# Propagation matmuls interleaved by column group, and six staging places for the compact tables

**Profiler page.** One profiled execution on the slowest core, in us unless ns is written; L12 is line 12 of the kernel. 1 busy time (PEld: TensorE's weight loads), 2 busy tenths in 40 slices (PEclk: granted clock), 3 DMA queues, 4 the chain that ended last, 5 costly groups with the idle time before them and its releaser, 6 DMA issues.

```text
span 4321.9 us, 65678 instructions
## 1 busy us (share of the span) xinstructions
PE 3892.8 (90%) x15882; PEld 2441.2 (56%) x15883; DVE 2567.3 (59%) x6324; ACT 2214.5 (51%) x3662; POOL 2128.6 (49%) x1582
## 2 busy tenths in 40 slices
PE   5999999999978888899999999999995556997888
PEld 2555555555556666688888888888882112322322
DVE  6555555555556667699999999999993111001111
ACT  4776767676634455566767667676762222000000
POOL 0025555555348888888888888888881000000000
PEclk9999999999978888899999999999998778998899
DMA  8952222222122222222223233222227998566643
GB/s 307 385 196 34 34 34 35 34 35 33 32 41 34 34 35 35 36 49 48 49 49 49 50 48 50 48 50 48 50 46 293 419 411 360 204 234 267 243 187 120
DMA packets 293089, 512.62 MB, mean 119 GB/s; under 512 B 153192, under 2 KB 228585, under 8 KB 275129
## 3 DMA queue, kind: packets, MB, share of 16 engines
q1 hardware_dynamic: 132232, 323.63, 21.4%
q0 software_dynamic: 137984, 39.44, 12.3%
q10 hardware_dynamic: 22832, 149.10, 8.3%
HBM read 360.07 MB, written 151.93 MB: 118 GB/s over the span
## 4 chain that ended last, share of the span: by engine, by line
PE 41%; DVE 24%; issue 14%; DMA 11%; POOL 9%; DVEq 2%; ACT 0%; POOLq 0%; SPq 0%; ACTq 0%
PE ps L654 26%; PE ps L724 12%; DMA adj_c<-prod 8%; DVE kept L997 7%; POOL both L418 5%; DVE kept L1007 4%; POOL kept L428 3%; DVE prod L898 2%; DVE kept L993 2%; DMA both<-kept 1%; PE ps L758 1%; DMA big<-adj_c 1%; DVEq L898 1%; DVE kept L1016 1%; DVE kept L980 1%
## 5 line engine op out<-in xcount | busy, mean ns | idle before, releaser
L654 PE MATMUL ps<-prod,big 128*128 128x238 f32 (+1 forms) x9408 | 2517.2, 426 | 89.8 <-DVE prod L898 82.6
L654 PEld LDWEIGHTS ps<-prod,big 128*128 128x128 f32 x9408 | 1803.7, 195 | 715.7 <-issue 511.1
L418 POOL DMA_INDIRECT both<-kept x784 | 1277.1, 1629 | 801.4 <-DMA both<-big 260.9
L505 ACT ACTIVATE big<-big 128x1024 f32<-128x1024 f32 (+1 forms) x392 | 581.5, 1483 | 871.3 <-PE ps L654 817.5
L428 POOL DMA_INDIRECT kept<-feat_dram,kept x784 | 846.7, 1080 | 341.8 <-issue 170.2
L500 ACT ACTIVATE big<-iota_b,kept 128x256 f32<-128x256 f32 (+1 forms) x1568 | 830.4, 600 | 0.0
L697 PE MATMUL ps<-w2mix,kept 65*128 65x384 f32 x1568 | 565.3, 503 | 29.3 <-ACT kept L540 19.1
L1007 DVE TENSOR_REDUCE kept<-kept 128x80 f32<-128x1280 f32 x392 | 561.8, 1473 | 0.0
L898 DVE SCALAR_TENSOR_TENSOR prod<-iota_a,kept,attr 128x416 f32<-128x416 f32 x784 | 475.7, 648 | 29.4 <-DMA attr<-in_ea 10.2
L724 PE MATMUL ps<-big,zring 128*32 128x512 f32 (+1 forms) x1120 | 367.9, 558 | 39.3 <-DMA big<-adj_c 21.8
L997 DVE TENSOR_TENSOR kept<-ps,kept 128x384 f32<-128x384 f32 x784 | 396.1, 546 | 0.0
(11 more groups left out here) (146 smaller groups left out, 1776.2 us busy)
## 6 DMA issues: line engine op xcount, KB each, us to landing
both<-big ACTq DMA_DIRECT2D x40, 2000.0 KB, 7.7
big<-both SPq DMA_DIRECT2D x50, 1600.0 KB, 10.5
big<-adj_c SPq DMA_DIRECT2D x48, 1600.0 KB, 8.7
big<-adj_w SPq DMA_DIRECT2D x32, 1600.0 KB, 8.5
kept<-keys_dram SPq DMA_DIRECT2D x392, 128.0 KB
adj_c<-prod ACTq DMA_DIRECT2D x50, 800.0 KB, 12.8
adj_w<-kept ACTq DMA_DIRECT2D x32, 800.0 KB, 14.4
kept<-in_wT SPq DMA_DIRECT2D x196, 128.0 KB
```

The lines of the kernel that those rows point to most:

```text
L418: pool.indirect_dma_start(both, bass.IndirectOffsetOnAxis(ap=sc_idx[:, 2 * d + j:2 * d + j + 1], axis=0), sc_val[:, d, j, :], None, bounds ...
L505: act.activation(onehot[:, q, :, 0:wide], dist2[:, :, 0:wide], ACT.Relu, scale=-1.0, bias=1.0).then_inc(s_oh[n], 1)
L654: mm = pe.matmul(part_sums(n, part, width), onehot[:, q, k, part * P:(part + 1) * P], prod[:, q, k, 0:HI[n] * width], start=False, stop=Fa ...
```

**Timings so far.**

| | before |
|---|---|
| time, median of 3 (lowest to highest) | 4319.28 us (4316.44 to 4327.35) |
| the profiled execution: its time / its span | 4323.96 us / 4321.9 us |
| PE busy | 3892.8 us (90%) |
| L724 matmuls (rounds 1 to 5), share of the chain | 12% |
| store `adj_c<-prod`, share of the chain | 8% |
| load `big<-adj_c`, share of the chain | 1% |

**Task.**

```python
# layer 2: norm = deg_inv_sqrt[row] * edge_weight * deg_inv_sqrt[col]
for _ in range(3):
    msg = norm[:, None] * out[row]
    agg = jax.ops.segment_sum(msg, col, num_segments=3125)
    out = jnp.clip(agg * 0.9 + 0.1 * y, 0.0, 1.0)
...
# layer 3: the same graph with weights 1 and self loops
for i in range(3):
    msg = wn[:, None] * z[src]
    z = jax.ops.segment_sum(msg, dst, num_segments=3125)
    z = jax.nn.relu(z)
    z = _batchnorm(z, gammas[i], betas[i])
```

**Change tried.** In rounds 1 to 5 blocks are taken two at a time (three at a time for the nine kept ones), with the loop over the seven banks outermost: neighbouring matmuls write the same bank on different partition groups. In round 0 the staging buffers from which halves are stored to HBM grow from two to six per table; they lie in `kept` blocks not yet filled, and the last eight halves of `adj_c` use two places in `prod` as before.

```diff
+WSTAGE, CSTAGE = 6, 6
+TO_PROD = 2 * (RING + KEPT - 4)
+def c_slot(j):
+    if j < TO_PROD:
+        return j % CSTAGE, j // CSTAGE
+    return CSTAGE + j % 2, (j - TO_PROD) // 2
...
-        stage_c = prod_all[:, 0:2 * HALF].rearrange("p (t n) -> p t n", t=2)
-        stage_w = kept[:, KEPT - 1, :].rearrange("p (t n) -> p t n", t=2)
+        stages = kept[:, :, :].rearrange("p k (t n) -> p (k t) n", t=2)
+        stage_w = stages[:, 0:WSTAGE, :]
+        stage_c = [stages[:, 2 * KEPT - 8 + t, :] for t in range(CSTAGE)]
+        stage_c += [prod_all[:, t * HALF:(t + 1) * HALF] for t in range(2)]
...
-                def block_times_z(m, values):
-                    pe.wait_ge(s_zr, r * 7 + (m // 4 + 1))
-                    g = 32 * (m % 4)
+                def blocks_times_z(blocks):
+                    pe.wait_ge(s_zr, r * 7 + (blocks[-1][0] // 4 + 1))
                     for n, (c0, w) in enumerate(NCOL):
-                        mm = pe.matmul(ps[g:g + 32, n, 0:w], zring[:, m % 8, :], values[:, c0:c0 + w],
-                                       start=(m < 4), stop=(m >= NA - 4), skip_group_check=True)
-                    mm.then_inc(s_mm, 1)
+                        for m, values in blocks:
+                            g = 32 * (m % 4)
+                            mm = pe.matmul(ps[g:g + 32, n, 0:w], zring[:, m % 8, :], values[:, c0:c0 + w],
+                                           start=(m < 4), stop=(m >= NA - 4), skip_group_check=True)
+                            if n == len(NCOL) - 1:
+                                mm.then_inc(s_mm, 1)
...
-                for i in range(RING // 2):
-                    ring_block(i)
+                for i in range(0, RING // 2, 2):
+                    ring_blocks(i)
...
-                for c in range(KEPT):
-                    block_times_z(RING // 2 + c, kept[:, c, :])
-                for i in range(RING // 2, RING):
-                    ring_block(i)
+                for c in range(0, KEPT, 3):
+                    blocks_times_z([(RING // 2 + c + k, kept[:, c + k, :]) for k in range(3)])
+                for i in range(RING // 2, RING, 2):
+                    ring_blocks(i)
...
             for j in range(2 * NA):
-                t = j % 2
+                t, before = c_slot(j)
                 dve.wait_ge(s_ld[j % 4], 16 * (j // 4 + 1))
-                if j >= 2:
-                    dve.wait_ge(s_cout[t], 16 * (j // 2))
-                V.tensor_copy(stage_c[:, t, :],
+                if before:
+                    dve.wait_ge(s_cout[t], 16 * before)
+                V.tensor_copy(stage_c[t],
```

More of the change, by code:

```diff
@@ L43 @@
 BEHIND = 3
+WSTAGE, CSTAGE = 6, 6
[4 more added lines that the diff above has]
+    return CSTAGE + j % 2, (j - TO_PROD) // 2
+C_STORED = [sum(c_slot(j)[0] == t for j in range(2 * NA)) for t in range(CSTAGE + 2)]
+W_STORED = [len(range(t, 2 * RING, WSTAGE)) for t in range(WSTAGE)]
 ORDER0 = [*range(RING // 2), *range(RING // 2 + KEPT, NA), *range(RING // 2, RING // 2 + KEPT)]
@@ L248, in gnn_program @@
         s_ccp = sem("c_half_copied")
-        s_wout = [sem(f"w_half{q}_stored") for q in range(2)]
-        s_cout = [sem(f"c_half{q}_stored") for q in range(2)]
+        s_wout = [sem(f"w_half{q}_stored") for q in range(WSTAGE)]
+        s_cout = [sem(f"c_half{q}_stored") for q in range(CSTAGE + 2)]
         s_aggc = sem("agg_copied")
@@ L355, in _ @@
             sp.wait_ge(s_ccp, 2 * NA)
-            for t in range(2):
-                sp.wait_ge(s_wout[t], 16 * RING)
+            for t in range(WSTAGE):
+                sp.wait_ge(s_wout[t], 16 * W_STORED[t])
             def load_round(r, adj):
@@ L370, in _ @@
             load_round(2, adj_w)
-            for t in range(2):
-                sp.wait_ge(s_cout[t], 16 * NA)
+            for t in range(CSTAGE + 2):
+                sp.wait_ge(s_cout[t], 16 * C_STORED[t])
             sp.wait_ge(s_mm, 2 * NA + RING // 2 + KEPT)
@@ L561, in _ @@
             for j in range(2 * NA):
-                i, half, t = j // 2, j % 2, j % 2
+                i, half = j // 2, j % 2
                 m = ORDER0[i]
                 act.wait_ge(s_ld[j % 4], 16 * (j // 4 + 1))
[L565 to L569, removed]
+                if i < RING:
+                    t = j % WSTAGE
+                    if j >= WSTAGE:
+                        act.wait_ge(s_wout[t], 16 * (j // WSTAGE))
+                    w_to = stage_w[:, t, :]
+                else:
+                    if j < 2 * RING + WSTAGE:
+                        act.wait_ge(s_wout[j - 2 * RING], 16 * W_STORED[j - 2 * RING])
+                    if j - 2 * RING >= 2 * KEPT - 8:
+                        t = j - 2 * RING - (2 * KEPT - 8)
+                        if t < CSTAGE:
+                            act.wait_ge(s_cout[t], 16 * C_STORED[t])
+                    w_to = stages[:, j - 2 * RING, :]
                 act.activation(w_to, big[:, j % 4, :].rearrange("p (n o) -> p n o", o=2)[:, :, 1],
@@ L574, in _ @@
                     act.dma_start(adj_w[m * P:(m + 1) * P, half * HALF:(half + 1) * HALF],
-                                  stage_w[:, t, :]).then_inc(s_wout[t], 16)
+                                  w_to).then_inc(s_wout[t], 16)
                 act.wait_ge(s_ccp, j + 1)
+                c_at = c_slot(j)[0]
                 act.dma_start(adj_c[m * P:(m + 1) * P, half * HALF:(half + 1) * HALF],
-                              stage_c[:, t, :]).then_inc(s_cout[t], 16)
+                              stage_c[c_at]).then_inc(s_cout[c_at], 16)
                 if half and i % 4 == 3:
@@ L594, in copy_sums @@
                     act.activation(aggT[:, c0:c0 + w], ps[:, n, 0:w], ACT.Copy).then_inc(s_agga, 1)
-            for t in range(2):
-                act.wait_ge(s_cout[t], 16 * NA)
+            for t in range(CSTAGE, CSTAGE + 2):
+                act.wait_ge(s_cout[t], 16 * C_STORED[t])
             copy_sums(0)
@@ L717, in spmm_round, with ring_blocks @@
                 pe.wait_ge(s_z, r + 1)
-                def block_times_z(m, values):
-                    pe.wait_ge(s_zr, r * 7 + (m // 4 + 1))
-                    g = 32 * (m % 4)
+                def blocks_times_z(blocks):
+                    pe.wait_ge(s_zr, r * 7 + (blocks[-1][0] // 4 + 1))
                     for n, (c0, w) in enumerate(NCOL):
-                        mm = pe.matmul(ps[g:g + 32, n, 0:w], zring[:, m % 8, :], values[:, c0:c0 + w],
-                                       start=(m < 4), stop=(m >= NA - 4), skip_group_check=True)
-                    mm.then_inc(s_mm, 1)
[L728 to L731, removed]
-                for i in range(RING // 2):
-                    ring_block(i)
+                        for m, values in blocks:
[4 more added lines that the diff above has]
+                                mm.then_inc(s_mm, 1)
+                def ring_blocks(first_i):
+                    blocks = []
+                    for i in (first_i, first_i + 1):
+                        pe.wait_ge(s_blk[i % 4], (r - 1) * (RING // 4 * 16) + (i // 4 + 1) * 16)
+                        blocks.append((i if i < RING // 2 else i + KEPT, big[:, i % 4, :]))
+                    blocks_times_z(blocks)
+                for i in range(0, RING // 2, 2):
+                    ring_blocks(i)
                 if norm:
@@ L1057, in _ @@
             for j in range(2 * NA):
-                t = j % 2
+                t, before = c_slot(j)
                 dve.wait_ge(s_ld[j % 4], 16 * (j // 4 + 1))
-                if j >= 2:
-                    dve.wait_ge(s_cout[t], 16 * (j // 2))
-                V.tensor_copy(stage_c[:, t, :],
+                if before:
+                    dve.wait_ge(s_cout[t], 16 * before)
+                V.tensor_copy(stage_c[t],
                               big[:, j % 4, :].rearrange("p (n o) -> p n o", o=2)[:, :, 0]).then_inc(s_ccp, 1)
-            for t in range(2):
-                dve.wait_ge(s_cout[t], 16 * NA)
+            for t in range(CSTAGE, CSTAGE + 2):
+                dve.wait_ge(s_cout[t], 16 * C_STORED[t])
             dve.wait_ge(s_half, NA)
```

**Estimate beforehand.** Rounds 1 to 5 were taken as bound by PE, round 0 by DMA. From 4319 us, 170 saved in five rounds and 5 in round 0 gave about 4144 us, range 4095 to 4200.

**Effect.** New time over old: 0.9612, so faster.

| | before | after |
|---|---|---|
| time, median (lowest to highest) | 4323.32 us (4316.44 to 4332.3) | 4155.74 us (4152.83 to 4157.7) |
| ratio to before | | 0.9612, 95% interval 0.96 to 0.9624 |
| span of the profiled execution | 4321.9 us | 4154.5 us |
| matmuls of rounds 1 to 5, share of the chain | 12% | 6% |

What follows compares the result with a forecast made beforehand.

Steps and rivals of the forecast that it cites:

- PE's own need in a round: Rounds 1 to 5: interleaved pairs and triples take about 5.2 us each, PE needing 57 us a round instead of 108.
- what the loads take back: Rounds 1 to 5: at 430 GB/s a pair loads in 7.6 us; a round comes to 69 to 75 us.
- The main cause: Rounds 1 to 5: column groups run in parallel, only instruction order keeps them apart; five rounds save about 170 us.
- The feared other side: Matmuls of two column groups into the same bank don't overlap: 5.4 us a block, 4450 us; slower given 0.04.
- The load of the kept blocks: Round 2's 38.9 us wait for adj_c: loads start earlier with PE, saving survives, less some 8 us where round 3 starts.
- Round 0: Bound by DMA, share 1.01 at 417 GB/s; more staging places cut no bytes; 5 us gain taken.

**Why the prediction was right, and where its sizes were off.**

The forecast was 4144 us, between 4095 and 4200; measured were 4155.7. Way and size came out, with the saving 168 us where 175 were forecast. In part that is luck: PE's own need in a round was priced 3 us too high, and what the loads take back 5 to 11 us too low, so that two errors of opposite sign partly cancel (both below).

**The main cause.** The kernel became faster because matmuls of neighbouring blocks now run side by side on different column groups of TensorE. The forecast took this from the trace of before, where the last matmuls of a block overlapped the first of the next. It holds: the step stays 0.43 us, but with two weight loads in it, and three for the kept blocks, and the matmuls of round 1 took 76.8 us instead of 110.8. With both blocks of a pair in one column group, and order, waits and loads as in the change, the kernel took 4441.1 us, 285 more than with the change and 2.6% more than before. With the new order of the matmuls alone, without the new staging, it took 4159.4 us. The Trainium skill, "TensorEngine Tiling (Array Packing)", section "Key Properties", states that different tiles can execute their weight loads and matmuls in parallel. The trace agrees: two and three loads to a step of 0.43 us.

**The feared other side**, that two column groups can't write one bank at the same time, would have given 4450 us. It did not occur: both matmuls of a step write the same bank, and the step is no longer. The Trainium skill, "PSUM — Partial Sum Buffer", section "PSUM bank collisions raise a hardware error", cites the rule that different column tiles may access one bank at the same time; the trace agrees, 0.43 us a step as before.

**What a round needs of PE** was put at 57 us. With the ring's loads cut to 32 of 3200 columns (the matmuls read whatever lies in the buffers; a single run) the matmuls of round 1 took 54.1 us. The sum had priced a pair at twelve steps, 5.2 us. Where data lie ready, the overlap into the next pair makes it ten (4.33 us). It is the overlap that the forecast itself had read at a block's end, fourteen instructions in ten steps, and then left out for pairs.

**What the loads take back** is the term that was mis-sized. The forecast had a round at 69 to 75 us of matmuls, 12 to 18 above the 57 of PE itself, and 33 to 39 us saved in each, 170 in all. Round 1 took 76.8 us, and the five rounds saved 32.4, 28.3, 35.0, 32.4 and 32.6, in all 160.7 us. The waits for loads, with what follows from them, take 22.7 us of round 1 (76.8 against 54.1 almost without these loads). Some 14 us of that PE stands idle (busy in 61.7 of 76 us). The rest, by the trace, is a slower restart and the overlap from pair to pair that is lost where the next pair isn't there; how much each takes was not measured apart.

The ring has four buffers, and both blocks of a pair come free only at its end. So it works like two buffers: in the change the first such wait lasts from the issue of two loads at 3654.9 until they have landed, 10.1 us later, longer than the single pair that PE still has. The forecast had priced these two loads by the rate alone, 7.6 us. With half the bytes the landing took 5.9 us and the matmuls of the round still 65.0. That four buffers freed one by one, or more of them, would help is not shown; no run changed the ring.

After the two long waits of round 1 (6.7 and 6.4 us) PE starts at 0.86 us a step, twice the 0.43 of its full clock; after a pause of 1.1 us (3717.8) it does not. The mean granted clock over the round's matmuls, pauses included, is 0.88, before 0.99. The matmuls that turn the sums took longer too after round 1, 8.8 us at a granted clock of 0.68 against 7.1 at 0.80 before, and after rounds 4 and 5, but not after round 3 (8.1 against 8.9).

**The load of the kept blocks** ahead of round 3 was forecast to move forward with the matmuls, its wait staying what it was, less some 8 us at the start of round 3. The wait was 38.9 us and is 39.5. Rounds 2 and 3 together saved 63.2 us, close to what two rounds of the others do (64.9), so a loss of 8 us at the start of round 3 does not show; that term was priced too high.

**Round 0** was forecast to gain 5 us, as DMA bounds it (share 1.01) and staging moves no fewer bytes. It gained 9.0 in the trace of the change and 7.9 with the staging alone, a kernel that took 4315.8 us (ratio 0.9971, 95% interval 0.9957 to 0.9986). DMA ran at 426 instead of 417 GB/s in its first part. The forecast was right in kind, a little low. Beside the new order the staging can't be told from the noise in the times of the whole kernel (4155.7 with it, ratio 0.9612; 4159.4 without, ratio 0.9603).

**What to carry to other kernels.**

Where a matmul's output fills only 32 of the 128 PSUM partitions, give neighbouring matmuls in program order different partition groups; an order that runs through one group for seven matmuls loses most of the overlap (4.32 us a block before, 5.4 with none at all, 4.33 a pair at best here), and the trace shows it as single weight loads, one per step. When a matmul loop becomes twice as fast, work out at once how its loads are released: taking blocks two at a time from a ring of four leaves one pair in reserve, and here the loads took back 22.7 of the 56.7 us that PE alone could have saved in a round (110.8 before, 54.1 with the ring's loads nearly gone). More staging for a stream that already fills the DMA engines brings only the little by which its rate rises, here 8 to 9 us of 385.

**What the runs showed of the hardware that was not expected.**

- Overlap goes further than the pair in hand: with four column groups in turn and all data ready, six weight loads fell in one step of 0.43 us (3654.14 with the ring's loads cut to 32 columns, and 3653.30 in the change itself, where the second pair lay ready), and pairs followed each other every 4.33 us although one pair by itself has twelve steps (5.2 us).
- Three column groups at once cost no more per step than one (0.43 us with three loads of kept blocks). So three streams of fp32 from SBUF were not a limit here. Four at once over a whole block was not tried.
- A wait of some 6.7 us ahead of a pair in the kernel after was followed by steps of 0.86 us until 0.43 us returned, 3.3 us later in round 1 (3665.3 to 3668.6, granted clock 0.51) and 5.8 us later in round 2 (3755.0 to 3760.8, after 6.8 us); the whole pair took 7.1 and 8.4 us. After a pause of 1.1 us (3717.8) the granted clock was 1.00 and the steps 0.43 us from the second on.
